# Mixture-of-experts stage: routing scatters whole rows into expert slots, and two accumulators collect the experts' results

## Chip, cores and metric

The kernel runs on one core of one Trainium2 chip. The metric is device time in microseconds (us), the median of three runs. One more execution was recorded by the hardware profiler; all rows below are from that one.

## What is computed

The program is a two-layer network in float32 on 4,096 tokens of 512 features: a state-space attention, a quantised feed-forward network ("FFN" below), a softmax attention, and a mixture of experts. The change touches the FFN's idle DMA queue and the whole last stage, whose reference is:

```python
scores = jax.nn.sigmoid(x_flat @ w_gate)                 # 4096 x 64 experts
_, topk_idx = jax.lax.top_k(scores, TOPK)                # 6 experts for each token
w = jnp.take_along_axis(scores, topk_idx, axis=-1)
w = w / w.sum(-1, keepdims=True) * ROUTE_SCALE
flat_e = topk_idx.reshape(-1)
...
pos = jnp.take_along_axis(jnp.cumsum(oh, axis=0), flat_e[:, None], axis=1)[:, 0] - 1
valid = pos < CAP                                        # 256 slots for each expert
...
x_disp = jnp.zeros((E, CAP, C), x.dtype).at[flat_e, pos].set(x_flat[token_ids], mode='drop')
up = jnp.einsum('ecd,edh->ech', x_disp, w_up)
g_r, v_r = jnp.split(up, 2, axis=-1)
out_r = jnp.einsum('ech,ehd->ecd', jax.nn.silu(g_r) * v_r, w_down)
y_ts = jnp.where(valid[:, None], out_r[flat_e, pos_c], 0.0)
routed = (y_ts.reshape(N, TOPK, C) * w[:, :, None]).sum(axis=1)
return (shared + routed).reshape(B, T, C)
```

`shared` is a small dense network that every token passes. The input to this stage is a layer norm of the residual `x`, and its output is added to `x`. Of 24,576 pairs of a token and an expert, those past an expert's 256th are dropped; there are 64 x 256 = 16,384 slots.

## The kernel before

Each layer is a stage of its own: the engines run their own instruction streams, tied by semaphores, and meet at the end of a stage. The last layer has three stages.

`route` walks over 32 tiles of 128 tokens. ACT normalises a tile (`xn`), PE transposes it and computes the gate's scores and the shared network, and DVE picks the six experts, numbers the slots by a matmul with a triangular matrix, and writes a target slot for each pair. SP stores the normalised tile to `xrows` (line 1467) and the residual with the shared part to `acc`, which is the output tensor (line 1469). POOL scatters, for each tile and each of the six choices, 128 entries of 8 bytes (token number and weight) into `slot_table` (line 1504): 192 indirect transfers. An entry whose target is out of bounds is skipped.

`slot_tokens` ("ids" in tile names) loads the table back (line 1679) and transposes it, so that `ids` and `half_weight` hold the token and half the weight of each slot, with a slot on each partition.

`experts` ("moe") walks over the 64 experts with two buffers of everything. POOL gathers an expert's 256 rows from `xrows` by two indirect transfers (line 1731), and SP loads its weights (lines 1767 and 1768). PE transposes the rows (1855), multiplies by `wu` (1864) and, after ACT's tanh and two DVE products, by `wd` (1872). ACT and DVE weight the result into `y`, and POOL adds its rows into `acc` by two indirect accumulating transfers (line 1742). A token's row may be hit by several experts, so an expert's add waits until the one before has landed:

```python
if type(e) is not int or e > 0:
    pool.wait_ge(added[1 - s], 32 * (i + s))
pool_carry(nc, pool, pad, carried, c)
```

`pool_carry` is a tiny POOL instruction (`moe_pad`, line 1417). On POOL's queue the order is gather(e+3), add(e), gather(e+4), add(e+1): a gather stands behind the add ahead of it, and an add waits for the landing of the add before.

Of the kernel before, what the change touches and what calls it, by code (L numbers as in the profile page):

```python
# [23 lines left out]
P = 128  # L24
# [597 lines left out]
def bit_ffn(nc, X, mean, rstd, residual, norm_w, w1T, s1, w2T, s2, identb):  # L622
# [3 lines left out]
    with Stage(nc, "ffn") as st:  # L626
# [15 lines left out]
        S = {n: st.sem(n) for n in names}  # L642
        block = st.block()
# [99 lines left out]
        def _(pool):  # L743
# [32 lines left out]
            nc.gpsimd.memset(zero[:, :], 0.0).then_inc(S["zero_done"], 1)  # L776
            pool.wait_ge(S["zero_done"], 1)
# [118 lines left out]
def layer0_ffn(nc, a, X, mean, rstd, identb):  # L896
    gv, wo = a["L0_ffn_w_gv"], a["L0_ffn_w_out"]
    with (nc.sbuf_tensor("w1T", [P, LT, F1], BF16) as w1T, nc.sbuf_tensor("w2T", [P, F2 // P, L], BF16) as w2T,
# [8 lines left out]
        bit_ffn(nc, X, mean, rstd, (res0, res1), a["L0_ffn_norm_w"], w1T, s1, w2T, s2, identb)  # L907
# [503 lines left out]
SKIPPED = 4 * MOE_SLOTS  # L1411


def pool_carry(nc, pool, pad, carried, n):

    pool.wait_ge(carried, n + 1)  # L1416
    nc.gpsimd.tensor_tensor(pad[:, 1:2], pad[:, 0:1], pad[:, 0:1], ALU.add).then_inc(carried, 1)  # L1417


def route(nc, a, X, shift, rstd, ident, xrows, acc, table):  # L1420

    with Stage(nc, "route") as st:
        xn, xT = st.sb("xn", [P, 2, L]), st.sb("xT", [P, 2, LT, P])
        wg, wu, wd = st.sb("wg", [P, LT, E1]), st.sb("wu", [P, LT, 2 * HS]), st.sb("wd", [P, L])
        e, th = st.sb("e", [P, 2, E1]), st.sb("th", [P, 2, P])  # L1430
        sg, h = st.sb("sg", [P, P]), st.sb("h", [P, P])
        s, t8, rest = st.sb("s", [P, E1 + 2]), st.sb("t8", [P, 8]), st.sb("rest", [P, E1 + 2])
        M, before = st.sb("M", [P, E1], BF16), st.sb("before", [P, E1], BF16)
        lower, ones = st.sb("lower", [P, P], BF16), st.sb("ones", [P, P], BF16)
        sm, ws, place, key, k8 = st.sb("sm", [P, E1]), st.sb("ws", [P, 1]), st.sb("place", [P, E1]), st.sb("key", [P, E1]), st.sb("k8", [P, 8])
        w6, junk, far = st.sb("w6", [P, TOPK]), st.sb("junk", [P, TOPK, E1]), st.sb("far", [P, TOPK])
        base, basei = st.sb("base", [P, E1]), st.sb("basei", [P, E1], I32)
        token, tokeni = st.sb("token", [P, 1]), st.sb("tokeni", [P, 1], I32)
        entry, target = st.sb("entry", [P, 2, TOPK, 2]), st.sb("target", [P, 2, TOPK], I32)
        none, nonei, zeros = st.sb("none", [E1, CAP, 2]), st.sb("nonei", [E1, CAP], I32), st.sb("zeros", [P, L])  # L1440
        pt, pz, pu = [st.ps(f"pt{i}", [P, LT, P]) for i in range(2)], [st.ps(f"pz{i}", [P, E1]) for i in range(2)], [st.ps(f"pu{i}", [P, 2, P]) for i in range(2)]
        po, pp = st.ps("po", [P, L]), st.ps("pp", [P, E1])
        S = {n: st.sem(n) for n in ("w_loaded made cleared none_done xn_done t_done t_out up_done e_done th_done h_done o_done x_done "
                                    "m_done place_done dve before_done target_ready x_out spare_out").split()}
        row_out, scattered = st.sems("row_out", 2), st.sems("scattered", 2)
# [3 lines left out]
        def loop(eng, body):
            with eng.Fori(0, NT // 2 - 1) as i:  # L1450
                body(2 * i + 1, 1, i)
                body(2 * i + 2, 0, i + 1)

        @block.sync
        def _(sp):
# [3 lines left out]
            sp.wait_ge(S["none_done"], 4)  # L1459
            sp.dma_start(table[:, :].rearrange("(e c) a -> e c a", c=CAP), none[:, :, :]).then_inc(S["cleared"], 16)  # L1460
            for j in range(ST):
                sp.dma_start(xrows[(NT + j) * P:(NT + j + 1) * P, :], zeros[:, :]).then_inc(S["spare_out"], 16)
            with sp.Fori(0, NT // 2) as i:
                for slot in range(2):
                    n = 2 * i + slot
                    sp.wait_ge(S["xn_done"], n + 1)
                    sp.dma_start(xrows[bass.ds(n * P, P), :], xn[:, slot, :]).then_inc(row_out[slot], 16)
                    sp.wait_ge(S["x_done"], 1 + n + 1)
                    sp.dma_start(acc[bass.ds(n * P, P), :], at(X, n)).then_inc(S["x_out"], 16)
            for slot in range(2):  # L1470
# [228 lines left out]
def experts(nc, wup, wdown, xrows, acc, ids, half_weight, ident):  # L1699


    with Stage(nc, "moe") as st:
# [20 lines left out]
        def _(pool):  # L1723
# [22 lines left out]
            for e in range(3):  # L1746
                gather(e, e % 2, e)
# [194 lines left out]
```

## Time and profile before

| | us |
|---|---|
| three runs | 3462.96, 3466.16, 3467.45 |
| median | 3466.16 |
| profiled execution, its own time | 3467.93 |
| its span (first to last instruction) | 3466.2 |
| stage `route`, about | 2638 to 2920 |
| `slot_tokens`, about | 2920 to 2924.5 |
| stage `experts` | 2924.5 to the end |
| FFN (`bit_ffn`), about | 697 to 1219 |

Busy times are PE 2728.9 us (79%), DVE 2209.8, ACT 1179.6 and POOL 1259.3. These are averages over stages with quite different limits, so the two stages that are rewritten have to be read by themselves. The profile also gives the share of time in which the 16 DMA engines work on packets, and TensorE's granted clock (1.00 is 2.4 GHz, 0.50 is 1.2 GHz).

### The profile page before, as it was taken

How to read it: one execution, taken by the hardware profiler on the slowest of the kernel's cores; microseconds unless marked ns; L12 is line 12 of the kernel's file. 1: busy time of each engine (PE TensorE's matmuls, PEld its weight loads, DVE VectorE, ACT ScalarE, POOL GpSimd, SP SyncE). 2: the span in 40 equal slices, each digit the busy share in tenths (PEclk: the TensorE clock that was granted, in tenths of full speed). 3: DMA queues.
4: the chain of work that ended last, by engine and by line, in shares of the span. 5: the costliest groups of instructions: out<-in, count | busy, mean ns of one | idle time of the engine just before them, and what ended most of it. 6: DMA issues, size and time to landing. Idle time of an engine off the chain costs nothing. (4 is left out here: it accounts for less than half of the span.)

```text
span 3466.2 us, 49610 instructions
## 1 busy us (share of the span) xinstructions
PE 2728.9 (79%) x13814; PEld 1401.5 (40%) x13814; DVE 2209.8 (64%) x5103; ACT 1179.6 (34%) x1589; POOL 1259.3 (36%) x1338
## 2 busy tenths in 40 slices
PE   5888885278888728999999999999986774777776
PEld 4555553233333302333334343333334553444444
DVE  7899996678888657666556565656633884323232
ACT  5211112633333303555444444444452221211121
POOL 0566661034434313111111111111102775666666
PEclk6899996589999958999999999999998887878787
DMA  5100003200000034443343433333302212888886
GB/s 182 35 18 18 21 18 130 112 4 0 0 0 0 14 65 83 76 71 62 63 70 66 76 62 63 62 63 62 56 1 46 67 67 68 179 169 173 172 177 126
DMA packets 199318, 242.56 MB, mean 70 GB/s; under 512 B 29325, under 2 KB 138125, under 8 KB 198672
## 3 DMA queue, kind: packets, MB, share of 16 engines
q1 hardware_dynamic: 164368, 176.63, 22.7%
q0 software_dynamic: 34816, 64.17, 10.2%
q8 instruction: 81, 1.33, 0.2%
q14 instruction: 53, 0.43, 0.1%
HBM read 166.40 MB, written 76.69 MB: 70 GB/s over the span
## 5 line engine op out<-in xcount | busy, mean ns | idle before, releaser
L1181 DVE TENSOR_REDUCE att_mx<-att_pm 128x1 f32<-128x512 f32 x1024 | 639.7, 683 | 231.1 <-PE att_pm L1351 225.9
L1249 ACT ACTIVATE att_pT<-att_pex 128x1024 f32<-128x1024 f32 x512 | 520.4, 1025 | 498.8 <-PE att_pex L1377 497.1
L1214 POOL TENSOR_TENSOR att_prt<-att_qf,att_prt 128x512 bf16<-128x512 f32 x64 | 73.9, 1155 | 1006.3 <-ACT att_prt L1242 1006.3
L1351 PE MATMUL att_pm<-att_ks,att_qs 96*128 96x512 bf16 x1024 | 370.0, 402 | 82.3 <-DVE att_mx L1181 55.2
L339 PE MATMUL ssm_y<-ssm_kv,ssm_strip 128*128 128x320 f32 x1280 | 373.4, 442 | 64.7 <-DVEq L386 36.9
L1377 PE MATMUL att_pex<-att_qs,att_ks 99*128 99x512 bf16 x1024 | 312.9, 388 | 10.4 <-ACT att_pT L1249 7.4
L339 PEld LDWEIGHTS ssm_y<-ssm_kv,ssm_strip 128*128 128x128 f32 x1280 | 235.3, 191 | 202.6 <-issue 93.5
L1364 PE MATMUL att_pav<-att_pT,att_va 128*32 128x512 f32 x2048 | 255.2, 617 | 17.7 <-issue 17.7
L372 DVE TENSOR_REDUCE qT<-ssm_terms 128x1024 f32 (+1 forms) x128 | 257.0, 2009 | 0.0
L1351 PEld LDWEIGHTS att_pm<-att_ks,att_qs 96*128 96x128 bf16 x1024 | 92.1, 99 | 397.9 <-DVE att_mx L1181 255.2
L1742 POOL DMA_INDIRECT out<-moe_y,moe_iy x128 | 204.4, 1597 | 57.0 <-issue 56.1
L1504 POOL DMA_INDIRECT slot_table<-route_entry,route_target x192 | 187.8, 978 | 54.7 <-issue 54.7
L300 POOL TENSOR_TENSOR ssm_kv<-ssm_kw 128x640 f32<-128x640 f32 x128 | 160.6, 1255 | 100.6 <-ACT ssm_kw L285 100.3
L310 POOL TENSOR_TENSOR ssm_terms<-ssm_terms 128x384 f32<-128x384 f32 x128 | 127.8, 998 | 162.2 <-DVE ssm_terms L366 162.2
L790 ACT ACTIVATE ffn_th<-ffn_pg,ffn_chalf 128x512 f32<-128x512 f32 x128 | 88.1, 688 | 282.1 <-PE ffn_pv L842 209.8
L842 PE MATMUL ffn_pg<-w1T,ffn_xqT 128*128 128x512 bf16 x512 | 133.9, 384 | 58.2 <-DVE ffn_hm L689 39.3
L1855 PE MATMUL moe_pt<-ident,moe_xg 128*128 128x128 f32 x512 | 91.0, 337 | 108.5 <-DMA moe_xg<-xrows,moe_ix 108.5
L1872 PE MATMUL moe_pd<-moe_wd,moe_h 64*128 64x512 f32 x256 | 161.6, 761 | 14.1 <-DVE moe_h L1819 14.1
L1864 PE MATMUL moe_pu<-moe_xT,moe_wu 128*128 128x256 f32 x512 | 162.6, 473 | 2.9 <-DMA moe_wd<-in_L_ffn_w_down 2.0
L1864 PEld LDWEIGHTS moe_pu<-moe_xT,moe_wu 128*128 128x128 f32 x512 | 114.2, 235 | 84.0 <-issue 61.2
L746 POOL TENSOR_TENSOR ffn_pad<-ffn_zero 128x1 f32<-128x1 f32 x128 | 33.4, 261 | 301.2 <-DVE ffn_sc L706 286.7
L284 ACT COPY ssm_qw<-qT 128x512 f32 x32 | 19.8, 619 | 360.3 <-DVEq L387 360.3
(269 smaller groups left out, 4624.3 us busy)
## 6 DMA issues: line engine op xcount, KB each, us to landing
qk_parts<-att_prt SPq DMA_DIRECT2D x64, 384.0 KB, 2.5
att_qs<-qk_parts SPq DMA_DIRECT2D x192, 128.0 KB, 4.3
att_ks<-qk_parts SPq DMA_DIRECT2D x192, 128.0 KB, 7.3
moe_wu<-in_L_ffn_w_up SPq DMA_DIRECT2D x64, 256.0 KB, 3.3
tin_xin<-in_x SPq DMA_DIRECT2D x16, 512.0 KB, 3.5
tin_cin<-in_ctx SPq DMA_DIRECT2D x16, 512.0 KB, 4.3
ssm_strip<-kpad SPq DMA_DIRECT2D x32, 256.0 KB, 3.1
tout_xin<-in_x SPq DMA_DIRECT2D x16, 512.0 KB, 3.5
```

Of the source, the lines that this page charges most:

```text
L300: nc.gpsimd.tensor_tensor(o, a, b, ALU.mult).then_inc(kv_done, 1)
L339: i = nc.tensor.matmul(py[2 * lt + half][:, 0:COLS], strip[:, s, (lt - mt) * P:(lt - mt + 1) * P], kv[:, s, mt, half * COLS:(half + 1) * C ...
L372: nc.vector.tensor_reduce(qT[:, lt, :, bass.ds(HD0 * h, HD0)], terms[:, lt % 2, :, 0:SUMMED * HD0].rearrange("p b (k j) -> p b j k", j=HD0 ...
L1181: nc.vector.tensor_reduce(mx[:, c:c + 1], pm[c % 2][:, :], AX.X, ALU.max).then_inc(S["mx_out"], 1)
L1249: nc.scalar.activation(pT[:, u % 2, h, :, :], pex[h % 2][:, :, :], ACT.Exp, scale=SCALE).then_inc(S["ex_out"], 1)
L1351: nc.tensor.matmul(pm[c % 2][:, :], qs[0:KS, s, j, q * P:(q + 1) * P], ks[0:KS, s, j, :], start=True, stop=True).then_inc(S["mx_mm"], 1)
L1364: mm = nc.tensor.matmul(pav[32 * i:32 * i + 32, :], va[:, s, 2 * half + k, (GH * g + i) * VW:(GH * g + i) * VW + 32], pT[:, half, i, k, :] ...
L1377: mm = nc.tensor.matmul(pex[h % 2][:, k, :], ks[0:KS + PARTS, s, GH * (u // 2) + h, key * P:(key + 1) * P], qs[0:KS + PARTS, s, GH * (u // ...
L1504: nc.gpsimd.indirect_dma_start(out=table[:, :], out_offset=bass.IndirectOffsetOnAxis(ap=target[:, slot, k:k + 1], axis=0), in_=entry[:, sl ...
L1742: nc.gpsimd.indirect_dma_start(out=acc[:, :], out_offset=bass.IndirectOffsetOnAxis(ap=iy[:, s, j:j + 1], axis=0), in_=y[:, s, j, :], in_of ...
L1864: mm = nc.tensor.matmul(pu[s][:, :], wu[:, s, k, :], xT[:, s, k, :], start=(k == 0), stop=(k == LT - 1))
L1872: mm = nc.tensor.matmul(pd[2 * s + j][:, :], h[:, s, j * P:(j + 1) * P], wd[:, s, :], start=True, stop=True)
```

## The change

The 8-byte table, the stored `xrows`, the ids stage and the gathers go. In their place a row of 577 floats (`ROW`: 512 features, the token number, 64 half weights) is scattered for each pair into `slot_rows`, which holds 16,384 such rows, so that an expert's 256 rows lie one behind the other and SP loads them with a plain transfer. Unfilled slots must read as zero rows with a token number out of bounds; SP writes those during the FFN stage, and clears a second accumulator `side_sum` there. Routing goes over eight groups of four tiles instead of 32 tiles. Experts with an even number add into the output, odd ones into `side_sum`, and each add waits for the add two experts back. At the end four accumulating transfers from DRAM to DRAM add `side_sum` to the output. Expert buffers are four deep, the loops are written out, and `pool_carry` is gone. The diff, cut to its core:

```diff
 def bit_ffn(...):
         @block.sync
             sp.dma_start(g[:, :], norm_w.rearrange("(a n) -> a n", a=1).broadcast_to([P, L])).then_inc(S["g_loaded"], 16)
+            sp.wait_ge(blank_made, 2)
+            for c in range(8):
+                src = bass.AP(tensor=blank[:, :].tensor, offset=blank[:, :].offset, ap=[list(blank[:, :].ap[0]), [0, MOE_SLOTS // P // 8], [1, ROW]])
+                sp.dma_start(rows[c * MOE_SLOTS // 8:(c + 1) * MOE_SLOTS // 8, :].rearrange("(p q) a -> p q a", p=P), src).then_inc(blanked, 16)
+            src = bass.AP(tensor=blank[:, :].tensor, offset=blank[:, :].offset, ap=[list(blank[:, :].ap[0]), [0, NT], [1, L]])
+            sp.dma_start(side.rearrange("(p q) a -> p q a", p=P), src).then_inc(blanked, 16)
+            sp.wait_ge(blanked, 16 * 9)
...
+ROW = L + 1 + E1
+RG = 4
+NRG = NT // RG
+XR = 3
 def route(...):
-            with pool.Fori(0, NT // 2) as i:
-                scatter(0, i)
-                scatter(1, i)
+            for g in range(NRG):
+                pool.wait_ge(S["target_ready"], g + 1)
+                for i in range(RG):
+                    for k in range(TOPK):
+                        nc.gpsimd.indirect_dma_start(out=rows[:, :], out_offset=bass.IndirectOffsetOnAxis(ap=target[:, g % XR, i, k:k + 1], axis=0),
+                                                     in_=xr[:, g % XR, i, :], in_offset=None, bounds_check=MOE_SLOTS - 1,
+                                                     oob_is_err=False).then_inc(scattered[g % XR], 16)
...
         @block.tensor
+            transposes(0)
+            scores(0)
+            up(0)
+            for g in range(NRG):
+                places(g)
+                if g + 1 < NRG:
+                    transposes(g + 1)
+                    scores(g + 1)
+                down(g)
+                if g + 1 < NRG:
+                    up(g + 1)
         @block.vector
+            for g in range(NRG):
+                chosen(g)
+                shared(g)
+                weights(g)
+                targets(g)
+                back(g)
...
 def experts(...):
+    XB, YB = 4, 4
         @block.sync
+            for e in range(E1):
+                s = e % XB
+                for j in range(ST):
+                    wait(sp, d_out[j], e - XB + 1)
+                wait(sp, S["iy_done"], e - XB + 1)
+                sp.dma_start(xg[:, s, :, :], rows[e * CAP:(e + 1) * CAP, :].rearrange("(j p) l -> p j l", p=P)).then_inc(x_loaded[s], 16)
+                sp.dma_start(wu[:, s, :, :], wup[e].rearrange("(k p) h -> p k h", p=P)).then_inc(w_loaded[s], 16)
+                sp.dma_start(wd[:, s, :], wdown[e]).then_inc(w_loaded[s], 16)
         @block.gpsimd
+            for e in range(E1):
+                s = e % YB
+                pool.wait_ge(S["iy_done"], e + 1)
+                for j in range(ST):
+                    pool.wait_ge(d_out[j], e + 1)
+                if e > 1:
+                    pool.wait_ge(added[(e - 2) % YB], 16 * ST * ((e - 2) // YB + 1))
+                for j in range(ST):
+                    nc.gpsimd.indirect_dma_start(out=(acc, side)[e % 2][:, :], out_offset=bass.IndirectOffsetOnAxis(ap=iy[:, s, j:j + 1], axis=0),
+                                                 in_=y[:, s, j, :], in_offset=None, bounds_check=NT * P - 1, oob_is_err=False,
+                                                 compute_op=ALU.add).then_inc(added[s], 16)
+            for s in range(YB):
+                pool.wait_ge(added[s], 16 * ST * (E1 // YB))
+            whole, part = (t.rearrange("(n m) l -> n (m l)", m=4) for t in (acc, side))
+            for c in range(4):
+                half = slice(c * NT * P // 16, (c + 1) * NT * P // 16)
+                pool.dma_start(whole[half, :], part[half, :], accum_op=ALU.add, max_dma_last_dim=8192).then_inc(S["merged"], 16)
+            pool.wait_ge(S["merged"], 64)
```

POOL's instructions in the expert loop before, one turn of two experts (`moe_pad` is the tiny instruction, `moe_xg` the gathered rows, `out` the accumulator):

```order
L1417 TENSOR_TENSOR moe_pad<-moe_pad 128x1
L1731 DMA moe_xg<-xrows,moe_ix 128x512 x2
L1735 REGISTER_ALU
L1737 REGISTER_ALU
L1739 ISA
L1416 REGISTER_ALU
L1417 TENSOR_TENSOR moe_pad<-moe_pad 128x1
L1742 DMA out<-moe_y,moe_iy 4096x512 x2
```

POOL's instructions after the change, for the last experts of the loop and the end of the program:

```order
L1697 DMA out<-moe_y,moe_iy 4096x512 x2
L1697 DMA side_sum<-moe_y,moe_iy 4096x512 x2
L1697 DMA out<-moe_y,moe_iy 4096x512 x2
L1697 DMA side_sum<-moe_y,moe_iy 4096x512 x2
L1705 DMA out<-side_sum 256x2048 x4
```

Nothing but the adds is left on POOL, they alternate between the two accumulators, and four transfers stand behind the last of them.

SP's queue after the change, where the FFN stage ends and where the experts begin (the next stage's rows between them are left out):

```order
L658 DMA ffn_g<-in_L_ffn_norm_w 128x512
L662 DMA slot_rows<-ffn_blank 2048x1x577 x8
L664 DMA side_sum<-ffn_blank 4096x1x512
...
L1462 DMA out<-X 128x512 x32
...
L1683 DMA moe_xg<-slot_rows 128x2x577
L1684 DMA moe_wu<-in_L_ffn_w_up 128x4x128
L1685 DMA moe_wd<-in_L_ffn_w_down 64x512
L1683 DMA moe_xg<-slot_rows 128x2x577
```

The rows of an expert moved from POOL's queue to SP's, ahead of its weights; the nine clearing transfers stand behind the FFN's only other load, and the stores of `xrows` are gone.

## Rows read from the trace of the kernel before

**Rows 1.** Chain that ended last, by line, shares of the span.

```profile
DMA out<-moe_y,moe_iy 8%; POOL out L1742 1%; DMA moe_xg<-xrows,moe_ix 1%; PE moe_pu L1864 1%; PE moe_pd L1872 1%; PE moe_pt L1855 0%; POOL moe_pad L1417 0%; POOL moe_xg L1731 0%; POOLq L1416 0%; POOLq L1742 0%; POOLq L1750 0%; POOLq L1735 0%; POOLq L1739 0%; DVE moe_h L1819 0%; DVE moe_sg L1817 0%
```

**Rows 2.** Windows, by stage: FFN, route, experts. Last columns PEclk, DMA share, GB/s.

```profile
697.00:1219.00 522.00, 406.60 (x2192) 181.99 (x2192) 422.05 (x869) 193.17 (x258) 196.79 (x258) 0.96 0.01 3
2638.00:2920.00 282.00, 181.76 (x1024) 138.75 (x1024) 200.51 (x1216) 55.78 (x129) 197.99 (x238) 0.83 0.22 66
2924.00:3464.00 540.00, 402.49 (x1280) 244.34 (x1280) 160.31 (x386) 103.52 (x192) 358.71 (x385) 0.78 0.80 165
```

**Rows 3.** Timeline of POOL, one expert: start us, us, engine, line, op, tiles, idle before.

```profile
3105.45 1.63 POOL L1742 DMA_INDIRECT out<-moe_y,moe_iy  x1 [0.59 <-issue]
3107.39 1.56 POOL L1742 DMA_INDIRECT out<-moe_y,moe_iy  x1 [0.30 <-issue]
...
3109.33 1.01 POOL L1731 DMA_INDIRECT moe_xg<-xrows,moe_ix  x1 [0.15 <-issue]
3110.64 0.98 POOL L1731 DMA_INDIRECT moe_xg<-xrows,moe_ix  x1 [0.30 <-issue]
3112.97 0.19 POOL L1417 TENSOR_TENSOR moe_pad<-moe_pad 128x1 f32<-128x1 f32 x1 [1.35 <-DMA out<-moe_y,moe_iy]
3113.75 1.64 POOL L1742 DMA_INDIRECT out<-moe_y,moe_iy  x1 [0.59 <-issue]
```

**Rows 4.** Windows in which loads, then adds, had the DMA engines.

```profile
2929.50:2932.50 3.00, 0.00 (x0) 0.00 (x0) 0.00 (x0) 0.00 (x0) 0.90 (x1) 0.50 1.02 293
2952.00:2954.00 2.00, 1.65 (x4) 0.67 (x4) 1.06 (x3) 0.47 (x1) 0.00 (x0) 1.00 1.05 320
...
2957.25:2961.00 3.75, 3.25 (x15) 1.70 (x13) 1.60 (x4) 0.96 (x2) 3.28 (x4) 1.00 0.97 128
3099.25:3103.00 3.75, 3.17 (x12) 1.61 (x10) 1.49 (x4) 0.59 (x1) 3.29 (x4) 1.00 1.03 116
...
2947.50:2951.00 3.50, 3.02 (x14) 1.96 (x13) 0.82 (x2) 0.69 (x1) 3.04 (x4) 1.00 1.03 133
```

**Rows 5.** DMA queues of the whole run (page, part 3): packets, MB, share of 16 engines.

```profile
q0 software_dynamic: 34816, 64.17, 10.2%
```

**Rows 6.** Timeline of PE, one expert at the full clock.

```profile
3417.19 1.99 PE L1864 MATMUL moe_pu<-moe_xT,moe_wu 128*128 128x256 f32 x8
3419.02 1.04 PE L1855 MATMUL moe_pt<-ident,moe_xg 128*128 128x128 f32 x8
3420.56 1.98 PE L1872 MATMUL moe_pd<-moe_wd,moe_h 64*128 64x512 f32 x4 [0.50 <-DVE moe_h L1819]
```

**Rows 7.** Timeline of POOL in route: the first scatter, and the last.

```profile
2659.16 1.22 POOL L1504 DMA_INDIRECT slot_table<-route_entry,route_target  x1 [0.64 <-issue]
...
2909.82 0.97 POOL L1504 DMA_INDIRECT slot_table<-route_entry,route_target  x1 [0.30 <-issue]
```

**Rows 8.** Timeline of the first tile in route: PE, then DVE.

```profile
2644.11 1.09 PE L1559 MATMUL route_pt<-ident,route_xn 128*128 128x128 f32 x4 [11.21 <-DMA route_wd<-in_L_ffn_w_shared_down]
...
2645.87 1.97 PE L1567 MATMUL route_pz<-route_wg,route_xT 128*128 128x64 f32 x8 [0.68 <-ACT route_xT L1519]
2652.18 1.12 PE L1577 MATMUL route_po<-route_wd,route_h 128*128 128x512 f32 x2 [0.63 <-DVE route_h L1616]
2652.26 0.55 DVE L1620 RECIPROCAL route_s<-route_e 128x64 f32<-128x64 f32 x1
```

**Rows 9.** Timeline of SP and POOL where routing ends and the experts begin.

```profile
2919.92 0.34 SPq L1679 DMA_DIRECT2D ids_raw<-slot_table  x1
2924.51 0.10 POOL L1724 MEMSET moe_pad<- 128x2 f32 x1 [13.71 <-POOLq L60]
```

**Rows 10.** Windows of PE alone: us, busy, granted clock, DMA share, GB/s.

```profile
3109.00:3117.00 8.00, 8.00 (x18) 0.50 0.82 173
```

**Rows 11.** DMA issues: transfer, queue, count, median us from issue to landing.

```profile
out<-moe_y,moe_iy POOLq DMA_INDIRECT x128, 5.2
```

**Rows 12.** Timeline of SP: a weight load issued beside the adds.

```profile
2948.62 0.38 SPq L1767 DMA_DIRECT2D moe_wu<-in_L_ffn_w_up  x1
```

More of the change, by code:

```diff
@@ L1441, in route @@
[L1441 to L1445, printed above, removed]
@@ L1447, in route, with wait @@
+        scattered = st.sems("scattered", XR)
         block = st.block()
[L1449 to L1452, printed above, removed]
+        def wait(eng, sem, value):
+            if value > 0:
+                eng.wait_ge(sem, value)
         @block.sync
@@ new lines, in transposes, with scores, up @@
+                    mm.then_inc(S["t_done"], 1)
+            def scores(g):
+                pe.wait_ge(S["t_out"], LT * (g + 1))
+                wait(pe, S["e_done"], g)
+                for i in range(RG):
+                    for k in range(LT):
+                        mm = nc.tensor.matmul(pz[:, i, :], xT[:, g % 2, k, i * P:(i + 1) * P], wg[:, k, :], start=(k == 0), stop=(k == LT - 1))
+                mm.then_inc(S["z_done"], 1)
+            def up(g):
+                wait(pe, S["h_done"], g)
@@ L1637, in body @@
-                ch.step(v.scalar_tensor_tensor(key[:, :], pp[:, :], float(CAP), M[:, :], ALU.is_lt, ALU.mult))
-                ch.step(v.tensor_tensor(key[:, :], key[:, :], place[:, :], ALU.mult))
-                v.tensor_tensor(before[:, :], before[:, :], M[:, :], ALU.add).then_inc(S["before_done"], 1)
+                wait(dve, S["place_done"], g)
+                for i in range(RG):
+                    ins = v.match_replace(rest[:, i, :], t8[:, i, :], s[:, i, :], -1.0)
+                ch.step(ins)
@@ new lines, in targets @@
+            def targets(g):
+                dve.wait_ge(S["place_done"], g + 1)
+                v.tensor_tensor(place[:, :, :], pp[:, :, :], base[:, :].rearrange("p (a e) -> p a e", a=1).broadcast_to([P, RG, E1]), ALU.add)
+                ch.step(v.scalar_tensor_tensor(key[:, :, :], pp[:, :, :], float(CAP), M[:, :, :], ALU.is_lt, ALU.mult))
+                for i in range(RG):
+                    ins = v.tensor_tensor(before[:, :], before[:, :], M[:, i, :], ALU.add)
+                    if i < RG - 1:
+                        ch.step(ins)
+                v.tensor_tensor(key[:, :, :], key[:, :, :], place[:, :, :], ALU.mult).then_inc(S["key_done"], 1)
+                dve.wait_ge(S["key_done"], g + 1)
@@ L1699, in experts, with back @@
-def experts(nc, wup, wdown, xrows, acc, ids, half_weight, ident):
+                wait(dve, scattered[g % XR], 16 * TOPK * RG * (g // XR))
+                ch.step(v.tensor_scalar(far[:, :, :], k8[:, :, 0:TOPK], 0.0, float(SKIPPED), ALU.is_equal, ALU.mult))
+                v.scalar_tensor_tensor(target[:, g % XR, :, :], k8[:, :, 0:TOPK], -1.0, far[:, :, :], ALU.add, ALU.add).then_inc(S["target_ready"], 1)
+            def back(g):
+                for i in range(RG):
+                    n = RG * g + i
+                    dve.wait_ge(S["o_done"], n + 1)
+                    v.scalar_tensor_tensor(at(X, n), po[i % 2][:, :], 0.5, at(X, n), ALU.mult, ALU.add).then_inc(S["x_done"], 1)
@@ L1880, in _ @@
[L1880 to L1897 removed]
+            transposes(0)
@@ L1900, in program, with layer1_ffn @@
+            for e in range(E1):
+                up(e)
+                if e + 1 < E1:
+                    transposes(e + 1)
+                down(e)
+def layer1_ffn(nc, a, X, rstd, shift, ident, rows, side, out):
+    acc = out.rearrange("b c l -> (b c) l")
+    route(nc, a, X, shift, rstd, ident, rows, acc)
+    experts(nc, a["L1_ffn_w_up"], a["L1_ffn_w_down"], rows, acc, side, ident)
 def program(nc, a, out):
+    rows = nc.dram_tensor("slot_rows", [MOE_SLOTS, ROW], F32, kind="Internal").ap()
+    side = nc.dram_tensor("side_sum", [NT * P, L], F32, kind="Internal").ap()
```

473 lines of the change are left out of this document (152 added, 321 removed).

## The prediction, as it was made

> **What bounds the kernel now.** I first read the chain of work that ended last [rows 1]: what holds most of it is the landing of the experts' adds, 8% of the span. So the end of the run hangs on transfers, and the two rewritten stages are read by themselves [rows 2]. The FFN stage has next to no DMA (share 0.01 over 522 us). Routing has a share of 0.22. The experts stage has 0.80 over 540 us, while its PE is busy for 402 us at a mean clock of 0.78.
>
> One expert on POOL [rows 3] shows the cycle: two adds issued 1.94 us apart, two gathers behind them, a wait for the landing of the adds, and the next add at 3113.75, 8.30 us after the one before. Of that, POOL issues for about 6.5 us and then waits. The question is whether the DMA engines rest meanwhile. They hardly do. Where only loads ran, 293 and 320 GB/s filled them (share 1.02 and 1.05); where only adds ran, 116 to 133 GB/s filled them (0.97 to 1.03) [rows 4]. An add of a row costs the engines some 2.4 times a load of it. That is the key to this change: of 540 us the engines work 0.80 x 540 = 432 us, and only the remaining 108 us can be won by a better order. The adds themselves stay.
>
> **Routing.** The number of POOL's scatters stays at 192. The first now starts at 2659.16 and the last at 2909.82 [rows 7], 250.7 us for 191 steps. Within a tile a step is 0.97 busy and 0.30 idle, 1.27 to 1.28 us; the rest are small waits. After the change the step may cost the same, or, with rows of 2,308 bytes instead of 8, as much as an add (1.94 us [rows 3]), or less than now, for which nothing speaks since one descriptor a row is left. The nearest row is the gather of 2,048-byte rows, 1.31 us from start to start [rows 3]: the size of a row hardly shows. I take 1.28, so 192 x 1.28 = 246 us, 6 less than now (250.7 and one step).
>
> The first scatter comes later, since a group of four tiles must be finished first. From the first transposes, now at 2644.11 [rows 8]: 16 transposes at 1.09/4 (4.4 us), a copy (0.6), four tiles of scores at 1.97 (7.9), and 16 half matmuls of 512 columns at 1.12/2 for the shared network (9.0), under which DVE picks the experts (four reciprocals of 0.55 and as much again in smaller steps). Then tanh (0.7), and about 8 us of DVE for the products, weights and targets. That is 30.6 us and ends near 2673 or 2674 if the weights land a little earlier: 14 us later than 2659.16. The row scatters move at most 24,576 x 2,308 bytes = 57 MB; the adds show how many pairs are valid. POOL's queue moved 64.17 MB [rows 5], of which the gathers are 16,384 x 2,048 bytes = 33.6 MB, so 30.6 MB of adds, or 14,900 rows, and 34.4 MB of row scatters. Routing's writes now run at 66/0.22 = 300 GB/s for a full share [rows 2], which makes 115 us of engine time in 246 us: covered. Without that cover it would be a backlog at the end. Now 10 us pass between the last scatter's start and the next stage's load at 2919.92 [rows 9]; an add lands in 5.2 us [rows 11], so 5 us go. The ids stage goes, 2919.92 to 2924.51 [rows 9], 4.6 us. Sum: +14 - 6 - 5 - 5 = -2 us.
>
> **Clearing in the FFN stage.** 37.8 MB of rows and 8.4 MB of `side_sum`, at 300 GB/s 154 us, behind the only load of a stage of 522 us without DMA [rows 2]: nothing, as long as the write rate stays above 46.2/522 = 89 GB/s. The cover gone, it costs up to 154 us. POOL's two memsets stand where it waits for DVE.
>
> **The expert loop.** Removed are 33.6 MB of gathers, added are 64 x 256 x 2,308 bytes = 37.8 MB of row loads; weights and adds stay. At the mean of 293 and 320 GB/s the 4.2 MB more cost 14 us: 446 us of engine time. What else could bound it is less: POOL issues two adds, 2 x 1.94 = 3.9 us an expert, 248 us; an add has two experts' time to land, and 3.9 us of issue with 5.2 to land [rows 11] and a little waiting make about 5 us an expert. PE needs 1.99, 1.04 less an overlap, a gap of 0.50 and 1.98 [rows 6], 5.6 us an expert with its waits at the full clock, 358 us; and if the clock stays at 0.78, the 402 us of today and 64 gaps of 0.6, 440 us. So the DMA engines become the bound, at 7.0 us an expert in place of 8.3. Loads run four experts ahead and no longer stand behind adds in POOL's queue, so I take a full share, 1.0, between 0.97 and 1.05 [rows 4]. With 8 us to fill (a row load of 0.6 MB, 2 us and its landing) and drain, 454 us: 86 less than 540. At a share of 1.05 it is 433 us, at 0.90 it is 504 us.
>
> By the Trainium skill ("DMA: Bandwidth & Descriptors", How a descriptor splits into AXI transactions) a read transaction starts only at a 256-byte boundary, so a descriptor that starts elsewhere fetches bytes that it doesn't use. Rows of 2,308 bytes start off that boundary nearly always, by an estimate 128 unused bytes on average, 5.5% of the row loads or 7 us, and the sum would be 3447. No run here has such rows.
>
> **The merge.** The last term stands alone at the end: 8.39 MB of `side_sum` are added from DRAM to DRAM, with no work beside. Nothing like it is in the trace. If it moved as fast as loads, 306 GB/s, it takes 27 us. As the adds, mean 126 GB/s [rows 4], 67 us. As an add and a load one after the other, 94 us. It is nearest to the adds, but its rows are 8 KB, four times theirs, which speaks for less; I take 60.
>
> **Sum.** The profiled execution took 3467.9 us, its span 3466.2; it stands 1.8 above the median. 3467.9 - 2 - 86 + 60 = 3440 us. A measurement of this kernel tells about 0.2%, 7 us, from no change.
>
> **Rivals.** *Loads and adds overlap.* They are now in two queues, SP's and POOL's. If an engine could move a load while an add waits for its read, PE would be the bound: 64 x 5.6 + 8 = 366 us for the loop, 3352 in all. Shares a little above 1 speak for it. Against it: a weight load issued at 2948.62 [rows 12], with the adds in flight from 2947.50 to 2951.00, and still only 133 GB/s passed [rows 4]. The Trainium skill says the same (same page, Issuing engines are not separate DMA queues): transfers of all queues end on the same 16 engines and interleave. By that rule the loop stays at 454 us and the time at 3440, and the row agrees.
>
> *The engines don't fill* (the other side). The merge costs 60 us for certain; the loop must pay for it. If the share stays at 0.85, because PE falls to the half clock in its waits (8 us busy throughout at 0.50 [rows 10], nearly a whole expert at double price) and returns buffers late, the loop takes 446/0.85 + 8 = 533 us and all 3519. It decides from a share of 0.94 on: there 446/0.94 + 8 = 482 us, and the gain of 58 is just the merge less routing's 2. Against it: four buffers, and a PE that is not the longest even at 0.78.
>
> *The scatter of long rows is dear.* At an add's 1.94 us a step, 192 x 0.66 = 127 us more: 3567. It decides from 1.28 + 28/192 = 1.43 us on. Against it is the gather's price.
>
> **Chances.** The forecast's mechanism, DMA engines full and a merge of 45 to 94 us, 0.55 (its own range 3405 to 3475); overlap 0.15; engines that don't fill 0.18; dear scatters 0.10; 0.02 for the rest. Faster by over 0.2% is most of the first (0.47) and the second: 0.62. Within 0.2%, the tops of the first and parts of the third: 0.10. Slower: 0.28. The range reaches from the overlap case to the unfilled one, 3350 to 3520, and leaves out the dear scatter.
>
> **What the new profile would show.** A DMA share near 1.0 in the expert loop and about 7.0 us from one pair of adds to the next; POOL waiting for adds two experts back; PE's transposes waiting for row loads, or not at all. A stretch of some 60 us at the end in which only DMA works. The first scatter near 2673 and steps of 1.28 us. An FFN stage as long as now. The prediction is wrong if loads and adds pass together at well over 220 GB/s for the whole loop, if the merge runs at another rate than adds, or if a scatter's step grows with its row.

## The result, and the profile after

The changed kernel took 3338.02 us, median of 4 runs (3330.05 to 3350.29), beside 3466.80 us for the kernel before (3462.96 to 3486.16, 4 runs): 0.9621 of it, 95% interval 0.9574 to 0.9667. The forecast was 3440 us with a range from 3350 to 3520. The direction was right, the size wrong by 100 us, and the time lies below the range.

The profiled execution has a span of 3348.6 us, 117.6 less than before. It is the longest of the four, 12 us above their median, so its stretches show a little less than the whole gain. Cut at the same events, the two spans compare as follows (starts of instructions, from the timelines; the loop ends where the merge is issued, or before, where the span ends):

| stretch | before us | after us | change | forecast |
|---|---|---|---|---|
| start to routing's first transposes | 2644.1 | 2650.1 | +6.0 | 0 |
| to the first scatter | 15.1 | 26.5 | +11.4 | +14 |
| first to last scatter | 250.7 | 255.6 | +4.9 | -6 |
| last scatter to the experts' first load | 15.3 | 7.1 | -8.2 | -10 |
| expert loop | 541.1 | 364.1 | -177.0 | -86 |
| merge and end | | 45.2 | +45.2 | +60 |

The windows of the changed kernel by stage answer to [rows 2]: FFN, routing, expert loop, merge, and 20 us of the loop (the columns are us, busy time of PE, PEld, DVE, ACT and POOL, then granted clock, DMA share, GB/s).

```profile
697.00:1219.00 522.00, 406.74 (x2192) 182.55 (x2192) 421.04 (x866) 193.07 (x258) 197.53 (x261) 0.96 0.30 91
2644.00:2933.00 289.00, 174.02 (x688) 111.25 (x688) 101.63 (x440) 49.44 (x81) 189.29 (x201) 0.71 0.40 152
2939.00:3303.00 364.00, 316.49 (x1280) 199.35 (x1280) 150.99 (x320) 105.56 (x192) 198.38 (x128) 0.96 1.03 257
3303.00:3347.00 44.00, 0.00 (x0) 0.00 (x0) 0.00 (x0) 0.00 (x0) 3.73 (x4) 0.50 0.93 191
3000.00:3020.00 20.00, 18.16 (x79) 11.59 (x78) 8.87 (x19) 6.50 (x12) 10.67 (x8) 1.00 1.11 278
```

The FFN stage is as long as it was with 91 GB/s of clearing in it. In the loop the share is near 1, as forecast, but it comes with 257 to 278 GB/s, where before a share of 1 stood beside 116 to 133 GB/s of adds [rows 4]. Well over 220 GB/s for the whole loop was one of the prediction's own signs of being wrong. PE's clock is 0.96 in place of 0.78.

The timeline of POOL and of PE around one expert of the changed kernel answers to [rows 3, 6].

```profile
3127.13 1.55 POOL L1697 DMA_INDIRECT out<-moe_y,moe_iy  x1 [2.29 <-DMA out<-moe_y,moe_iy]
3128.98 1.55 POOL L1697 DMA_INDIRECT out<-moe_y,moe_iy  x1 [0.30 <-issue]
3131.88 1.55 POOL L1697 DMA_INDIRECT side_sum<-moe_y,moe_iy  x1 [1.35 <-DMA side_sum<-moe_y,moe_iy]
...
3124.38 1.99 PE L1765 MATMUL moe_pu<-moe_xT,moe_wu 128*128 128x256 f32 x8
3126.33 1.09 PE L1756 MATMUL moe_pt<-ident,moe_xg 128*128 128x128 f32 x8
3127.75 1.98 PE L1773 MATMUL moe_pd<-moe_wd,moe_h 64*128 64x512 f32 x4 [0.32 <-DVE moe_h L1740]
3129.66 1.99 PE L1765 MATMUL moe_pu<-moe_xT,moe_wu 128*128 128x256 f32 x8
```

From one up to the next PE takes 5.28 us, at the full clock and with only the short wait for `moe_h` between. POOL starts its pairs 4.4 to 6.1 us apart around here, 5.24 in the mean of four, and in between waits for adds two experts back. That is the picture of the rival "loads and adds overlap", whose number for the loop was 366 us.

Routing and the end, in the timeline of the changed kernel (PE's first transposes, POOL's first and last scatter, SP's first load, POOL's merge), answer to [rows 7 to 9].

```profile
2650.11 3.76 PE L1529 MATMUL route_pt<-ident,route_xr 128*128 128x128 f32 x16 [11.16 <-DMA route_wd<-in_L_ffn_w_shared_down]
2676.56 1.26 POOL L1484 DMA_INDIRECT slot_rows<-route_xr,route_target  x1 [30.30 <-DVE route_target L1638]
2932.16 0.97 POOL L1484 DMA_INDIRECT slot_rows<-route_xr,route_target  x1 [0.30 <-issue]
2939.26 0.38 SPq L1683 DMA_DIRECT2D moe_xg<-slot_rows  x1
3303.37 3.73 POOL L1705 DMA_DIRECT2D out<-side_sum  x4 [2.37 <-DMA side_sum<-moe_y,moe_iy]
```

The row of POOL's queue on the page, and the row of the adds among the DMA issues (median us to landing), answer to [rows 5, 11].

```profile
q0 software_dynamic: 34880, 73.15, 9.1%
```

```profile
out<-moe_y,moe_iy POOLq DMA_INDIRECT x64, 7.7
```

POOL's queue moved 9 MB more, and its packets took less engine time, 9.1% of 3348.6 us = 305 us, than before, 10.2% of 3466.2 = 354. An add now lands in 7.7 us, not 5.2: each is slower, and the loop is faster.

### The profile page after: what moved, and what is told of

The parts are those of the page before. It is cut to its first block and busy times, and to the rows that moved or that the text cites. A ratio compares the mean times of both kernels' runs of the same rounds, so it can differ in the third digit from the quotient of the medians.

```text
span 3348.6 us, 44739 instructions
## 1 busy us (share of the span) xinstructions
PE 2637.4 (79%) x13476; PEld 1330.9 (40%) x13476; DVE 2099.6 (63%) x4256; ACT 1174.3 (35%) x1541; POOL 1094.7 (33%) x1050
## 5 line engine op out<-in xcount | busy, mean ns | idle before, releaser
L1484 POOL DMA_INDIRECT slot_rows<-route_xr,route_target x192 | 187.8, 978 | 99.1 <-issue 57.1
L1773 PE MATMUL moe_pd<-moe_wd,moe_h 64*128 64x512 f32 x256 | 126.9, 616 | 28.3 <-DVE moe_h L1740 28.2
L1388 PEld LDWEIGHTS att_pex<-att_qs,att_ks 99*128 99x128 bf16 x1024 | 99.8, 100 | 105.4 <-issue 17.3
L1765 PE MATMUL moe_pu<-moe_xT,moe_wu 128*128 128x256 f32 x512 | 133.5, 406 | 6.3 <-DMA moe_wd<-in_L_ffn_w_down 5.4
L1697 POOL DMA_INDIRECT out<-moe_y,moe_iy x64 | 99.2, 1550 | 108.2 <-DMA out<-moe_y,moe_iy 45.9
L365 DVE TENSOR_TENSOR ssm_terms<-ssm_y,ssm_qw 128x320 f32<-128x320 f32 x256 | 124.3, 485 | 16.0 <-PE ssm_y L339 4.5
L853 PE MATMUL ffn_pv<-w1T,ffn_xqT 128*128 128x512 bf16 x512 | 133.0, 383 | 0.0
```

Source lines behind the costliest of these rows:

```text
L853: i = nc.tensor.matmul(ps[j % 2][:, :], xqT[:, s, k, :], w1T[:, k, col:col + L], start=(k == 0), stop=(k == LT - 1))
L1388: mm = nc.tensor.matmul(pex[h % 2][:, k, :], ks[0:KS + PARTS, s, GH * (u // 2) + h, key * P:(key + 1) * P], qs[0:KS + PARTS, s, GH * (u // ...
L1484: nc.gpsimd.indirect_dma_start(out=rows[:, :], out_offset=bass.IndirectOffsetOnAxis(ap=target[:, g % XR, i, k:k + 1], axis=0), in_=xr[:, g ...
L1765: mm = nc.tensor.matmul(pu[e % 2][:, :], wu[:, e % XB, k, :], xT[:, e % 2, k, :], start=(k == 0), stop=(k == LT - 1))
L1773: mm = nc.tensor.matmul(pd[ST * (e % 2) + j][:, :], h[:, e % 2, j * P:(j + 1) * P], wd[:, e % XB, :], start=True, stop=True)
```

## The experiments

Theory 1 is the prediction's: an engine that works on an add is taken, so engine times of loads and adds sum up. Theory 2: an engine shown busy with an add mostly waits, and moves loads meanwhile. Theory 3: only the number of pairs in flight counts.

**Transfers by themselves** (`bench`). The experts' stage becomes stages with one kind of transfer, or two (the edit is cut to its calls, with comments added):

```diff
-        (experts: loads, transposes, up, tanh, down, weighting, adds, merge)
+        stage("lo", N, 0, 0)         # 32 experts' loads, 4 in flight
+        stage("a1", 0, N, 1)         # 32 pairs of adds, 1, 2, 4 pairs in flight,
+        stage("a2", 0, N, 2)         #   each into an accumulator of its own
+        stage("a4", 0, N, 4)
+        stage("la1", N, N, 1)        # both
+        stage("la2", N, N, 2)
+        stage("la4", N, N, 4)
+        merge("m8", 4, True); merge("m2", 1, True); merge("c8", 4, False)
```

> The experts stage is replaced by ten stages that only move data (the output lacks the experts' part): 32 experts' loads alone; 32 pairs of adds alone with one, two and four pairs in flight (into as many accumulators); loads and adds together, again with one, two and four pairs; then three moves of 8.4 MB from DRAM to DRAM: adding in rows of 8 KB, adding in rows of 2 KB, plain copy. All theories: loads alone 31.5 MB at about 306 GB/s, 103 us; adds with one pair in flight 7.7 us a pair (1.94 and 5.2 of landing and a wait), 250 us. Theory 1, the prediction's (an engine that works on an add is taken, so engine times add up): loads and adds together with two pairs take the sum, 3.2 + 3.8 us a pair, 225 us, and four pairs help no further. Theory 2 (an engine that is shown busy with an add mostly waits, and moves loads meanwhile): together they take little more than the longer of the two, 4 to 5 us a pair, 130 to 160 us, at over 220 GB/s. Theory 3 (it is the number of pairs in flight alone that matters): with one pair in flight loads change nothing, and adds alone get faster with each pair more until POOL's issue, 3.1 us a pair, 100 us, is the bound. Merge: adding in rows of 8 KB 44 us as in the changed kernel; rows of 2 KB 67 us if it is the row's length that makes the expert adds slow, 44 us if not; plain copy 27 us.

The windows of the seven stages in that order, each while its transfers ran (la1 while loads still ran; la4 while most adds did):

```profile
3007.00:3115.00 108.00, 0.00 (x0) 0.00 (x0) 0.00 (x0) 0.00 (x0) 0.00 (x0) 0.50 1.06 280
3122.00:3372.00 250.00, 0.00 (x0) 0.00 (x0) 0.00 (x0) 0.00 (x0) 99.17 (x64) 0.50 0.53 67
3377.00:3507.00 130.00, 0.00 (x0) 0.00 (x0) 0.00 (x0) 0.00 (x0) 98.41 (x64) 0.50 0.98 125
3516.00:3635.00 119.00, 0.00 (x0) 0.00 (x0) 0.00 (x0) 0.00 (x0) 99.17 (x64) 0.50 1.02 138
3650.00:3775.00 125.00, 0.00 (x0) 0.00 (x0) 0.00 (x0) 0.00 (x0) 34.09 (x22) 0.50 1.09 278
3942.00:4122.00 180.00, 0.00 (x0) 0.00 (x0) 0.00 (x0) 0.00 (x0) 99.14 (x64) 0.50 1.09 259
4134.00:4240.00 106.00, 0.00 (x0) 0.00 (x0) 0.00 (x0) 0.00 (x0) 88.65 (x58) 0.50 1.10 244
```

And its timeline of POOL: one pair in flight alone, the same beside loads, two pairs beside loads (the second add of a pair is left out in these two), and the three moves of 8.4 MB.

```profile
3130.20 1.55 POOL L1684 DMA_INDIRECT side_sum<-y,iy  x1 [4.64 <-DMA side_sum<-y,iy]
3132.05 1.55 POOL L1684 DMA_INDIRECT side_sum<-y,iy  x1 [0.30 <-issue]
3138.10 1.54 POOL L1684 DMA_INDIRECT side_sum<-y,iy  x1 [4.50 <-DMA side_sum<-y,iy]
...
3666.79 1.54 POOL L1684 DMA_INDIRECT side_sum<-y,iy  x1 [8.58 <-DMA side_sum<-y,iy]
3678.60 1.55 POOL L1684 DMA_INDIRECT side_sum<-y,iy  x1 [8.41 <-DMA side_sum<-y,iy]
...
4079.02 1.55 POOL L1684 DMA_INDIRECT side_sum<-y,iy  x1 [4.33 <-DMA side_sum<-y,iy]
4082.72 1.55 POOL L1684 DMA_INDIRECT side<-y,iy  x1 [0.30 <-issue]
4090.55 1.54 POOL L1684 DMA_INDIRECT side_sum<-y,iy  x1 [4.42 <-DMA side_sum<-y,iy]
...
4324.41 3.71 POOL L1715 DMA_DIRECT2D side_sum<-side  x4 [72.36 <-PEq L57]
4368.24 5.20 POOL L1715 DMA_DIRECT2D side_sum<-side  x4 [40.13 <-PEq L57]
4413.83 2.20 POOL L1717 DMA_DIRECT2D side_sum<-side  x4 [40.39 <-PEq L57]
```

Four pairs in flight alone are issued every 3.71 us (two issues of 1.85 us), so POOL is their bound, and the share reads 1.02 at 138 GB/s. With loads beside them the adds are issued at the same 3.71 us, 106 GB/s more pass, and the share reads 1.10. So a share of 1 had not meant a full engine: theory 1 falls. With two pairs in flight, the 31.5 MB of loads and the 16.8 MB of adds (0.52 MB a pair, by the bytes of POOL's queue) took 186 us together, 48.3 MB at 259 GB/s; apart they take 112 (at 280 GB/s) and 134 (at 125). Theory 1 had 225 us for it and theory 2 had 130 to 160, so theory 2 falls as well: there is a common limit near 260 GB/s. Four pairs make the two together no faster: from the first issue at 4133.7 to the last bytes at about 4322 it is 188 us. The 16.8 MB of adds beside the loads cost 186 - 112 = 74 us. Beside loads an add costs its bytes at 227 GB/s, 1.23 times a load and not 2.4 times. Of theory 3, adds alone do gain from pairs in flight (7.9, 4.1 and 3.7 us a pair), but with one pair loads stretch the cycle from 7.9 to 11.8 us: beside loads each landing comes later, and with one pair in flight nothing covers that.

The merge in rows of 8 KB and in rows of 2 KB took 43.8 and 45.6 us from start to the next start (a few us of stage change in each), the plain copy 30.4 (to the span's end). So the row length hardly matters.

**One part of the change at a time.** `before_two_acc` adds to the kernel before the clearing of `side`, the alternation and the merge, and leaves the gathers where they were:

```diff
-                if type(e) is not int or e > 0:
-                    pool.wait_ge(added[1 - s], 32 * (i + s))
+                if type(i) is not int or i > 0:
+                    pool.wait_ge(added[s], 32 * i)
...
-                    nc.gpsimd.indirect_dma_start(out=acc[:, :], ...
+                    nc.gpsimd.indirect_dma_start(out=(acc, side)[s][:, :], ...
```

> The kernel before with the two accumulators alone: side cleared in the FFN stage, adds alternate, an add waits for the adds two experts back, the merge at the end; gathers stay in POOL's queue. If the second accumulator is most of the gain: the loop falls to POOL's issue, 2 x 1.94 + 2 x 1.3 = 6.5 us an expert, 416 us and less where the issue is shorter, plus a merge of 44: 3468 - 540 + 416 + 44 = 3390. If the loads by SP's queue are what counts (gathers in the same queue as the adds stand in line behind them): the loop stays near 500 us, and with the merge the time is 3468 or more. By the prediction's added engine times: 432 us of engine time and 8, with the merge 3412.

It took 3410.12 us, 0.9832 of before (0.9814 to 0.9850). In the loop before, POOL waited 80.9 us for landings:

```profile
POOL moe_pad L1417 <- DMA out<-moe_y,moe_iy: 80.9, 61, 2.7
```

POOL's timeline of `before_two_acc`, one expert:

```profile
3161.53 1.63 POOL L1748 DMA_INDIRECT out<-moe_y,moe_iy  x1 [0.16 <-PE moe_pt L1866]
3163.46 1.57 POOL L1748 DMA_INDIRECT out<-moe_y,moe_iy  x1 [0.30 <-issue]
3164.51 0.75 POOL L1423 TENSOR_TENSOR moe_pad<-moe_pad 128x1 f32<-128x1 f32 x1
3165.42 1.01 POOL L1737 DMA_INDIRECT moe_xg<-xrows,moe_ix  x1 [0.15 <-issue]
3166.74 0.98 POOL L1737 DMA_INDIRECT moe_xg<-xrows,moe_ix  x1 [0.30 <-issue]
3167.74 0.20 POOL L1423 TENSOR_TENSOR moe_pad<-moe_pad 128x1 f32<-128x1 f32 x1
3168.10 1.63 POOL L1748 DMA_INDIRECT side_sum<-moe_y,moe_iy  x1 [0.16 <-PE moe_pt L1866]
```

No wait for a landing is left: POOL issues without rest, 6.57 us an expert, and that is the loop's bound (439 us from the first load to the merge, at a share of 1.00 and 217 GB/s in its middle). Theory 1 had 440 us for this loop and 3412 in all, the nearest of the three expectations. Here POOL's issue (64 x 6.57 = 420 us and the ends) and added engine times come to nearly the same, so this run doesn't tell them apart; `bench` does. The other half is `after_one_acc`, the changed kernel with one accumulator and no merge:

```diff
-                if e > 1:
-                    pool.wait_ge(added[(e - 2) % YB], 16 * ST * ((e - 2) // YB + 1))
+                if e > 0:
+                    pool.wait_ge(added[(e - 1) % YB], 16 * ST * ((e - 1) // YB + 1))
...
-                    nc.gpsimd.indirect_dma_start(out=(acc, side)[e % 2][:, :], ...
+                    nc.gpsimd.indirect_dma_start(out=acc[:, :], ...
```

> The changed kernel with one accumulator: every add goes to the output and waits for the adds of the expert before, no merge. If the second accumulator is what counts: a pair of adds takes 1.94 + 5.2 to land + waits, 7.7 us, and with loads beside them up to 9.3 us (landing 7.7): 493 to 595 us for the loop instead of 366, less the merge of 44: 3421 to 3523. If the row loads by SP's queue are what counts: the adds land fast enough, the loop stays within 20 us of 366, and without the merge the time is 3300 to 3320.

It took 3531.44 us, 1.0184 of before (1.0165 to 1.0204): slower than before by 64 us and just above the expected 3421 to 3523, with a loop of 599. Its waits (engine, line, what it waited for: us, times, longest):

```profile
ACT moe_y L1719 <- DMA out<-moe_y,moe_iy: 427.8, 56, 9.6
DVE moe_iy L1739 <- DMA out<-moe_y,moe_iy: 368.9, 56, 8.4
POOL out L1697 <- ACT moe_y L1719: 329.7, 55, 7.6
```

The third row is not to be taken at its word. ACT rewrites a `moe_y` buffer as soon as the add four experts back has landed; at that same moment POOL may issue the next add, three experts back. ACT's instruction is only the last that ended there. All three rows are one wait, for the landing of the pair in flight, 9.4 us a cycle. An add lands in 6.8 us here (median) and in 5.2 before. It is as in `bench`, where loads that run freely make the one pair later. So neither part gives the gain: two accumulators alone bring 57 us, the rest of the change without the second one (row loads by SP, four buffers, grouped routing) loses 64, and together they bring 129.

**What bounds the new loop.** Two runs change only the bytes. `after_no_weights` loads weights for the first four experts alone (the first part of the edit below, with PE's wait for weights to match), `after_double_weights` loads all of them twice (the second part):

```diff
+                if e < XB:
                     sp.dma_start(wu[:, s, :, :], ...)
                     sp.dma_start(wd[:, s, :], ...)
...
+                sp.dma_start(wu2[:, s, :, :], wup[e].rearrange("(k p) h -> p k h", p=P)).then_inc(w_loaded[s], 16)
+                sp.dma_start(wd2[:, s, :], wdown[e]).then_inc(w_loaded[s], 16)
```

> The changed kernel with the experts' weights loaded only for the first four experts, and those used for all (so the experts' part is computed with wrong weights): 23.6 MB fewer to load in the loop. If what bounds the loop is the bytes of all transfers together, at some 260 to 270 GB/s whatever their kind (theory 2 as the bench left it), PE is left as the bound: 64 x 5.0 to 5.3 us and 8, 330 to 345 us for the loop in place of 366, DMA share well under 1, 200 GB/s; the whole 3300 to 3320. If PE or the adds already set the pace: 366 us as before. By the prediction's added engine times: 446 - 77 = 369 us.

> The changed kernel with every expert's weights loaded twice, the second time into tiles that nobody reads: 25.2 MB more in the loop, 119 MB in all. If the bytes of all transfers bound it at 260 to 272 GB/s: 437 to 457 us and 8 for the loop, 80 to 100 us more than 366; the time 3420 to 3440. If PE or the adds set the pace and the engines have room: under 20 us more. By the prediction's added engine times, loads at 306 GB/s: 82 us more on top of 366.

And in `lagged_down` PE does an expert's down after the next expert's up and transposes, so that `moe_h` is ready; `lagged_down_xb` has six load buffers for it, and `lagged_no_weights` also loads weights for four experts alone:

```diff
                 up(e)
                 if e + 1 < E1:
                     transposes(e + 1)
-                down(e)
+                if e > 0:
+                    down(e - 1)
+            down(E1 - 1)
```

> The changed kernel with PE's down matmuls one expert later (after the next expert's up and transposes), and the copies out of PSUM with them, so that PE doesn't wait for moe_h. If PE sets the pace of the loop, 0.5 us an expert go: 64 x 0.5 = 32 us, about 3306. If the DMA engines set it (their share is 1.03 already), nothing changes: 3338. If the adds on POOL set it (landing 7.7 and waits two experts back), 64 x 5.0 us remain at best, and POOL waits more for DMA.

> The changed kernel with the down matmuls one expert later and six buffers for the loads in place of four. In the run with four buffers PE waited for loads where it had waited for moe_h. If that was for want of buffers (a buffer is returned one expert later): now 64 x 5.0 us, 325 to 335 us for the loop, 3300 to 3315 in all. If the rate of all transfers is the bound, about 268 GB/s: 350 to 360 us, 3330 to 3345.

> The down matmuls one expert later (four buffers), and the experts' weights loaded only for the first four experts and used for all (so the experts' part is computed with wrong weights). If the loop of the changed kernel is bound by PE and by the bytes of all transfers at nearly the same time, then with 23.6 MB out of the way the lag pays at last: 64 x 5.0 us and 8, 325 to 335 us from the first load to the merge, where the same without the lag took 353 and the lag with all bytes 368. If the lag costs somewhere else (copies out of PSUM, adds issued later): 350 us or more.

| kernel | loop us | MB in the loop | time us | ratio to before (interval) |
|---|---|---|---|---|
| changed | 364.1 | 93.6 | 3338.02 | 0.9621 (0.9574 to 0.9667) |
| `after_no_weights` | 353.4 | 70.0 | 3334.60 | one run |
| `after_double_weights` | 468.7 | 118.8 | 3439.46 | one run |
| `lagged_down` | 367.9 | 93.6 | 3349.95 | 0.9664 (0.9643 to 0.9686) |
| `lagged_down_xb` | 371.5 | 93.6 | 3355.57 | 0.9672 (0.9656 to 0.9688) |
| `lagged_no_weights` | 336.0 | 70.0 | 3327.50 | one run |

`after_no_weights` came out above the 330 to 345 us expected with PE as the bound. A window of it, and all that PE waited for from 2960 us on:

```profile
2960.00:3270.00 310.00, 280.62 (x1176) 178.38 (x1175) 138.08 (x295) 96.78 (x177) 182.90 (x118) 1.00 1.00 205
```

```profile
PE moe_pd L1774 <- DVE moe_h L1741: 31.2, 61, 1.4
```

PE waits for no load and sets the pace, and still the DMA share reads 1.00, at 205 GB/s, where the expectation had it well under 1. Theory 1's added engine times had 369 us for these bytes; with the lag they take 336.0.

What PE waits for in the loop tells why the lag brought nothing. The waits of PE, from 2960 us on, in the changed kernel, then in `lagged_down`, then in `lagged_no_weights`:

```profile
PE moe_pd L1773 <- DVE moe_h L1740: 27.7, 57, 1.4
PE moe_pu L1765 <- DMA moe_wd<-in_L_ffn_w_down: 5.4, 7, 1.2
PE moe_pt L1756 <- DMA moe_xg<-slot_rows: 1.4, 4, 0.4
```

```profile
PE moe_pu L1775 <- DMA moe_wd<-in_L_ffn_w_down: 25.5, 32, 1.5
PE moe_pt L1766 <- DMA moe_xg<-slot_rows: 9.3, 13, 1.9
```

```profile
PE moe_pt L1767 <- DMA moe_xg<-slot_rows: 9.5, 18, 1.1
```

The 27.7 us for `moe_h` are gone, and 34.8 us for loads stand in their place. With fewer bytes they don't, and the lag pays 353.4 - 336.0 = 17 us. So the loop has two bounds within about 10 us of each other: PE with its gap, 353 us, and all bytes together, at 253 to 257 GB/s (93.6 MB in 364.1, 118.8 in 468.7). To lift PE's alone brings nothing, and to lift the bytes alone about 10 us. The doubled weights' 105 us lie above the 80 to 100 expected, and the prices of `bench` give 450 us for that loop, 4% too few. Buffers weren't it: six are no better than four. Why the lag seems even to cost some us stays open; the loop of the unchanged code took 358 to 367 us in three profiled runs, and `pre_lag` below takes 9.5 us more than `pre` for the same bytes.

**Routing, and a version that is faster.** `after_rg2` takes two tiles a group in place of four (`RG = 2`, `XR = 4`). `pre` adds to it ten slots of weights that SP fills during routing and the loop then uses in turn, and `pre_lag` the lag on top. `after_again` is the changed kernel once more, for the same chip as the last two. From the edit of `pre`:

```diff
-RG = 4
+XW = 10
+RG = 2
...
+            for e in range(XW):
+                sp.dma_start(wuk[:, e, :, :], a["L1_ffn_w_up"][e].rearrange("(k p) h -> p k h", p=P)).then_inc(S["w_ahead"], 16)
+                sp.dma_start(wdk[:, e, :], a["L1_ffn_w_down"][e]).then_inc(S["w_ahead"], 16)
```

> The changed kernel with groups of two tiles in routing in place of four, and four slots for them in place of three. Issue of 192 scatters by POOL, 1.28 us each, stays; the first can start after half the work: of the 32.4 us ahead of it some 10 to 13 go. If POOL's issue bounds routing throughout: 3325 to 3330, 8 to 12 us faster than the changed kernel. If DVE's smaller steps cost more than POOL's 7.7 us a tile (12 groups of waits now), the gain is lost: 3338 or more.

> The changed kernel once more, for comparison with the next two on one chip: 3338, ratio 0.962.

> The changed kernel with routing's groups of two tiles, and with the weights of ten experts loaded during routing into ten slots that the expert loop then uses in turn, so 3.9 MB of the loop's 93.6 are moved to where the DMA engines have room. If both bounds of the loop lie close together (bytes at 255 GB/s, PE 353 us): 351 to 356 us for the loop, 9 to 13 less; 3320 to 3327 in all. If only PE mattered: 3330 to 3335, as with the groups of two alone. If the loads slow the scatters of routing: more.

> The same with the down matmuls one expert later. If the bytes bound the loop: 89.7 MB at 255 GB/s, 352 us, no gain over the one without the lag (3320 to 3327). If PE bounds it: 330 us, about 3300.

| kernel | transposes to first load us | loop us | time us | ratio to before (interval) |
|---|---|---|---|---|
| `after_again` | 292.9 | 357.9 | 3341.61 | 0.9637 (0.9621 to 0.9652) |
| `after_rg2` | 274.0 | 366.8 | 3335.16 | 0.9607 (0.9591 to 0.9623) |
| `pre` | 273.6 | 354.3 | 3323.01 | 0.9583 (0.9566 to 0.9599) |
| `pre_lag` | 273.5 | 363.8 | 3329.21 | 0.9613 (0.9587 to 0.9640) |

From the transposes to the first load it is 285 to 293 us over the runs with groups of four, and 274 with groups of two: 11 to 19 us less, more than the 8 to 12 expected of the whole. In `after_rg2` the first scatter comes after 17.4 us (26.5 in the changed kernel), and the waits for the next group's targets, 11.6 us of POOL in the changed kernel, fall to 0.3. Of that the whole time of `after_rg2` shows little: beside `after_again` its profiled run wins 18.9 us there, and loses 8.9 in a loop with the same code and 5.1 ahead of routing. `pre` is the fastest here, 18.6 us below `after_again` on the same chip. In the profiled runs 19.3 us are routing's and 3.6 the loop's, less 4.3 ahead of routing; the loop is PE's now (it waits 24.1 us for `moe_h` and 3.4 for loads). With the lag PE waits 24.7 us for row loads instead, and the run is no faster.

## Why the prediction was wrong

**The loop, the step that failed.** The prediction said that adds "filled" the engines at 116 to 133 GB/s and that "an add of a row costs the engines some 2.4 times a load of it", and so made 446 us of engine time that a better order could not shorten. Its own rows allow another reading. An add of 128 rows of 2,048 bytes is at most 0.26 MB and was issued every 1.94 us [rows 3], which makes 135 GB/s at most: the 116 to 133 GB/s were what POOL issued, not what the engines could take. `bench` bears that out, with 138 GB/s at an issue of 1.85 us, and 106 GB/s of loads beside it at the same issue. The share is the time that packets took, and an add's packets take long alone (0.53 at 67 GB/s, where loads read 1.06 at 280); when loads come beside them the total rises to 257 to 278 GB/s with the share hardly higher. What an engine does while an add's packet is open, no run shows. At the prices that `bench` shows, the term would have been 63.0 MB of loads at 280 GB/s, 225 us, and 30.6 MB of adds at 227, 135 us: 360 us, where 364.1 were measured (357.9 and 366.8 in repeats).

The evidence that I set against the overlap, a weight load issued beside adds at 133 GB/s [rows 4, 12], showed little. The loads of `moe_wu` took 2.7 to 5.6 us to land in that loop, so this one, issued at 2948.62, landed at 2951.3 at the earliest, behind the window that ends at 2951.00. How much of it lay inside the window is not known; from 2952 to 2954 there passed 320 GB/s [rows 4].

The rival "loads and adds overlap" had the right number, 366 us, and half of its reason. PE is a bound at 5.28 us an expert, but the bytes are one too, 10 us further on; and the two queues are not enough, since `after_one_acc` has them and is slower than before. Loads do pass beside adds, and it takes a second pair in flight for that to help POOL. Its 3352 for the whole lies near the profiled run's 3350.3 by luck: the merge was 15 us cheaper than in its sum, and routing and what stands ahead of it 16 us dearer.

By the Trainium skill ("DMA: Bandwidth & Descriptors", Issuing engines are not separate DMA queues) transfers of all issuers end on the same 16 engines and interleave. The runs agree: loads and adds have one limit together, 259 GB/s in `bench`. My conclusion that the loop must then keep 454 us did not follow from that rule; it came from the share.

The 7 us that the prediction estimated for rows of 2,308 bytes are isolated by no run. With such rows, loads alone passed at 280 GB/s in `bench`; without them it was 293 and 320 GB/s, in windows of 2 to 3 us [rows 4].

**Before the loop.** The first scatter was right within 3 us. The step of 1.28 us held with rows of 2,308 bytes (0.97 busy and 0.30 idle in the rows), which settles the rival of the dear scatter. What was missed is that a group of four tiles leaves POOL waiting for targets, 11.6 us: +4.9 in place of -6. The end of routing was right within 2. The clearing is hidden, as forecast; the 6 us ahead of routing are no part of the change as far as can be seen, since that start varies from 2638.8 to 2654.3 us over the runs with the same code ahead of it.

**The merge.** Right in kind, a stretch at the end in which only transfers work, and too dear: 60 forecast, 45.2 measured. The adds' 126 GB/s had no bearing on it, for those were bound by POOL's issue and by pairs in flight. It is 1.4 times a plain copy of the same bytes.

**The rival of the engines that don't fill** is refuted by the loop's rate, waits and clock: 257 GB/s passed, PE waited only 6.8 us for loads from 2960 us on, and its clock was 0.96.

## What to carry to other kernels

A DMA share of 1 does not say that the engines have no room: compare the GB/s beside it with the best that the same engines move in other stretches, and price a kind of transfer in company, not alone. Where two waits lie within some per cent of each other, removing one shows little; take the other away in an experiment that leaves work out, and see whether the first then pays. Two edits can need each other: here one alone changes the time by -57 us, the other by +64, and both by -129.

## What the runs showed of the hardware

Rows of 8 bytes and of 2,308 bytes are scattered at the same 1.28 us of POOL for 128 rows. Indirect adds alone reach 67, 125 and 138 GB/s with one, two and four pairs in flight, at a share of 0.53, 0.98 and 1.02. Loads with them bring the total to 244 to 278 GB/s, and lengthen the cycle of a single pair in flight from 7.9 to 11.8 us. An adding move of 8.4 MB from DRAM to DRAM takes 43.8 us in rows of 8 KB and 45.6 in rows of 2 KB, a plain copy 30.4.
